# Four edits in a two-layer attention, feed-forward and routed-expert kernel: wider stack loads, an earlier gate product, fewer dummy products, default rows at another place

## The edit

The stacks are loaded by one transfer of 32 partitions for each quad, and not by two of 16; the source pattern repeats the k parts with a step of zero and takes the two overlapping pairs of q parts with a step of one part. The bytes are the same; `STACK_LOADS` counts 8 for 16. GpSimd multiplies the gate by gamma ahead of the last inversion of layer 0, and not after it. The dummy products ahead of the wait for the maximum are 8 for 24, those ahead of the first attention batch 5 for 12. VectorE writes the default rows of batch b-2 in batch b behind the copies `oT<-pv` and `x2T<-misc`, and not those of b-1 ahead of them at the end of batch b; only in the last batch the old place is kept too.

```diff
-STACK_LOADS = 2 * 2 * HPG
+STACK_LOADS = 2 * HPG
...
+            def part_rows(n, par, j, first, count):
+
+                heads = parts_dram[n][par, 0].rearrange("(d h) n -> d (h n)", d=HD)
+                h = j * GROUPS + first
+                return heads[:, h * SEQ:(h + count) * SEQ]
+
             def load_keys(par, first, n, loaded):
-                src = parts_dram[1][par].rearrange("i (d h) n -> (i d) h n", d=HD)
                 for j in range(HPG):
-                    for c in range(2):
-                        at = QUAD * j + c * PARTS * HD
-                        sp.dma_start(stack_k[at:at + PARTS * HD, par, first:first + n, :].bitcast(F32),
-                                     src[:, j * GROUPS + first:j * GROUPS + first + n, :]).then_inc(loaded, 16)
+                    rows_ = part_rows(1, par, j, first, n)
+                    src = bass.AP(rows_.tensor, rows_.offset, [[0, 2], [HEADS * SEQ, PARTS * HD], [1, n * SEQ]])
+                    sp.dma_start(stack_k[QUAD * j:QUAD * (j + 1), par, first:first + n, :].bitcast(F32), src) \
+                        .then_inc(loaded, 16)
...
             def load_queries(par, first, n, loaded):
                 for j in range(HPG):
-                    for c in range(2):
-                        at = QUAD * j + c * PARTS * HD
-                        src = parts_dram[0][par, c:c + PARTS].rearrange("i (d h) n -> (i d) h n", d=HD)
-                        sp.dma_start(stack_q[at:at + PARTS * HD, par, first:first + n, :].bitcast(F32),
-                                     src[:, j * GROUPS + first:j * GROUPS + first + n, :]).then_inc(loaded, 16)
+                    rows_ = part_rows(0, par, j, first, n)
+                    src = bass.AP(rows_.tensor, rows_.offset, [[P * SEQ, 2], [HEADS * SEQ, PARTS * HD], [1, n * SEQ]])
+                    sp.dma_start(stack_q[QUAD * j:QUAD * (j + 1), par, first:first + n, :].bitcast(F32), src) \
+                        .then_inc(loaded, 16)
...
             gate_weights()
-            keep_busy(24)
+            keep_busy(8)
             pe.wait_ge(abs_all_done, 1)
...
                     feed(1)
-                    keep_busy(12)
+                    keep_busy(5)
                     pe.wait_ge(stack_ones_set, 64)
...
                 if prep:
                     copy_x2T(b + 1)
+                if b > 1:
+                    default_rows(b - 2, par)
+                if prep:
                     split(b + 1, 1)
                     split(b + 1, 0)
...
                     weigh(b - 1)
+                if post and is_last(b):
                     default_rows(b - 1, 1 - par)
...
+            def gate_columns():
+
+                pool.wait_ge(setup_copied, 1)
+                pool.wait_ge(columns_loaded, 48)
+                nc.gpsimd.tensor_scalar(gated[:], gateT[:], columns[:, 0:1], None, ALU.mult).then_inc(gated_done, 1)
+
             def layer0(b, par):
+                if is_last(b):
+                    gate_columns()
                 norm_invert(pool, norm_a, b + 1)
...
             batches(pool, layer0)
-            pool.wait_ge(setup_copied, 1)
-            pool.wait_ge(columns_loaded, 48)
-            nc.gpsimd.tensor_scalar(gated[:], gateT[:], columns[:, 0:1], None, ALU.mult).then_inc(gated_done, 1)
```

## What the kernel has to compute

```python
# layer 0: causal attention with one head, then an int8 product with a scale over ALL tokens
x = ln(x + softmax(mask(x@Wq @ (x@Wk).T) * 128**-0.5) @ (x@Wv) @ Wo)
x_scale = max(abs(x).max() / 127, 1e-5)              # one number for all 8 x 512 tokens
x = ln(x + round(x / x_scale) @ W8.T * x_scale * weight_scale + bias)
# layer 1: attention with 16 heads of width 8 (LoRA merged into the weights), then routed experts
x = ln(x + attention16(x) @ Wo1 + bo)
t = layer_norm(x, gamma, beta);  logits = t @ gate.T;  top1 = argmax(logits)
rank = tokens ahead with the same expert;  keep = rank < 256
x = ln(x + keep * softmax(logits)[top1] * expert[top1](t))   # gelu(t @ wi) @ wo
```

## Baseline

| what | value |
|---|---|
| time, median of 3 | 462.2 us (460.97 to 462.98) |
| profiled execution: its own time; its span | 462.96 us; 461.2 us |
| PE, ACT, DVE, POOL busy | 402.1, 305.8, 272.2, 137.6 us |
| layer 1 attention: first score product, last exponential starts | 117.7 us, 388.7 us |
| ACT exponentials of layer 1 (L1645) | 256, 245.7 us busy, 38.0 us idle ahead of them for score products |
| stack transfers for the first step: issue of 8 for k, of 8 for q | from 107.64 for 3.62 us, from 111.30 for 3.65 us |
| granted clock 88 to 92, 92 to 107, 107 to 112, 112 to 118 us | 0.65, 1.00, 0.58, 0.78 |
| granted clock 130 to 388 us | 1.00 |

### One profiled run, no edit

One profiled execution on the slowest core, in us unless ns is written; L12 is line 12 of the kernel. 1 busy time (PEld: TensorE's weight loads), 2 busy tenths in 40 slices (PEclk: granted clock), 3 DMA queues, 4 the chain that ended last, 5 costly groups with the idle time before them and its releaser, 6 DMA issues. The chain is left out here.

```text
span 461.2 us, 9228 instructions
## 1 busy us (share of the span) xinstructions
PE 402.1 (87%) x2944; PEld 202.0 (44%) x2944; DVE 272.2 (59%) x1018; ACT 305.8 (66%) x416; POOL 137.6 (30%) x177
## 2 busy tenths in 40 slices
PE   5999999776689899899899899899898888779990
PEld 4778787554213233233233233233232222567980
DVE  1377776358235568768668668668656345621552
ACT  2666574000589989899799899799798997202320
POOL 7021122120300303522612612612521422540674
PEclk9999999897699999999999999999999999979996
DMA  7593000004769097295295284295295100015850
GB/s 209 116 285 92 23 0 2 1 1 155 143 171 128 2 205 95 71 219 82 98 192 80 96 188 70 101 182 73 84 186 70 34 1 18 13 40 110 234 166 26
DMA packets 38747, 46.83 MB, mean 102 GB/s; under 512 B 8064, under 2 KB 28436, under 8 KB 36896
## 3 DMA queue, kind: packets, MB, share of 16 engines
q1 hardware_dynamic: 36640, 42.99, 43.2%
q0 software_dynamic: 2048, 3.07, 2.0%
HBM read 28.26 MB, written 20.02 MB: 105 GB/s over the span
## 5 line engine op out<-in xcount | busy, mean ns | idle before, releaser
L1645 ACT ACTIVATE probs<-unit 128x1024 f32<-128x1024 f32 x256 | 245.7, 1021 | 41.6 <-PE unit L878 38.0
L917 PE MATMUL pv<-probs,v 128*32 128x512 f32 x1024 | 138.1, 610 | 5.9 <-issue 5.6
L878 PE MATMUL unit<-stack_q,stack_k 32*128 32x512 f32 x512 | 66.4, 502 | 16.9 <-ACT probs L1645 11.8
L878 PEld LDWEIGHTS unit<-stack_q,stack_k 32*128 32x128 f32 x512 | 25.2, 183 | 72.7 <-issue 67.6
L1780 POOL DMA_INDIRECT dispatch<-rows,slot x32 | 32.3, 1008 | 28.4 <-DVE rows L1395 15.4
L571 PE MATMUL unit<-ident,identb 128*128 128x256 bf16 x232 | 34.1, 311 | 3.8 <-DVE slot L1414 2.7
L917 PEld LDWEIGHTS pv<-probs,v 128*32 128x32 f32 x1024 | 20.5, 108 | 37.7 <-issue 26.5
L1762 POOL TENSOR_TENSOR rstd_t<-eps_t,half_power 128x4 f32<-128x4 f32 x8 | 8.5, 1057 | 77.3 <-DVE eps_b L1326 77.3
L571 PEld LDWEIGHTS unit<-ident,identb 128*128 128x128 bf16 x232 | 25.0, 112 | 10.7 <-DVE slot L1414 3.0
L301 POOL TENSOR_SCALAR norm_f_eps<-norm_f_moments 128x4 f32<-128x4 f32 x8 | 1.8, 230 | 93.2 <-DVE norm_f_moments L294 93.2
L1097 DVE TENSOR_REDUCE neg_max<-unit 128x1 f32<-128x128 f32 (+3 forms) x32 | 15.6, 487 | 17.8 <-PE unit L611 16.9
(11 more groups left out here) (212 smaller groups left out, 637.7 us busy)
## 6 DMA issues: line engine op xcount, KB each, us to landing
stack_k<-parts_dram_k SPq DMA_DIRECT2D x56, 128.0 KB, 5.4
stack_q<-parts_dram_q SPq DMA_DIRECT2D x56, 128.0 KB, 8.8
parts_dram_k<-parts_k SPq DMA_DIRECT2D x8, 512.0 KB, 2.8
parts_dram_q<-parts_q SPq DMA_DIRECT2D x8, 512.0 KB, 2.7
dispatch<-empty_row SPq DMA_DIRECT2D x1, 2080.0 KB, 12.2
oT<-in_L_attn_x SPq DMA_DIRECT2D x8, 256.0 KB, 3.7
wi<-in_L_ffn_wi SPq DMA_DIRECT2D x8, 256.0 KB, 3.6
wo<-in_L_ffn_wo SPq DMA_DIRECT2D x8, 256.0 KB, 3.5
```

The source lines that it names most:

```text
L878: last = nc.tensor.matmul(score_bank(par, u, j), stack_k[rows, par, g, mt * P:(mt + 1) * P], stack_q[rows, par, g, :], start=True, stop=no ...
L917: last = nc.tensor.matmul(pv[QUAD * j:QUAD * (j + 1), :], v1[:, par, mt, g * HPG + j, :], probs[:, (2 * v + j // 2) % DEPTH, j % 2, :], st ...
L1645: nc.scalar.activation(probs[:, w % DEPTH, :, :], unit_of(par, w)[:], ACT.Exp).then_inc(exp1_done, 1)
```

## Measured

The edit cost 39.5% of the run time.

| | before | after |
|---|---|---|
| time, median | 462.59 us | 646.88 us |
| ratio to before, 95% interval | | 1.3955 (1.3858 to 1.4053) |
| span of the profiled execution | 461.2 us | 643.1 us |
| granted clock, mean over the span | 0.961 | 0.815 |
| ACT idle ahead of the exponentials, for score products | 38.0 us | 224.8 us |

The kernel became 40% slower; 451.4 us had been forecast. In the profile's page of the kernel before, these are the lines of the 40 slices for PE and the DMA engines, and that of SyncE's DMA queue (packets, MB, share of 16 engines over the span).

A forecast was written before the change was run, and what follows sets the result against it. Three places had their own bounds: TensorE between the layers, transfer issue at attention's start, VectorE's default rows at batch ends. Terms of 5.0, 1.5 and 4.3 us summed to 10.8 us, giving 451.4 us, range 446.5 to 456.5.

The forecast's parts named there:

- stack loads of later batches are off the path: In attention, loading the stacks for later batches was taken to add nothing to the kernel's time; no size given.
- The clock, named as the strongest way to a slower kernel: Fewer dummies might keep the clock low for 45 us more of attention: some 13 us on top, 464.5 us; slower 0.03.
- The gate product: Between the layers, an early gate product and eight dummies start the spread of the maximum near 86.8, 5.0 us sooner.
- The start of attention with eight transfers: First scores come sooner as eight transfers take about 3.7 us less to issue than sixteen; 1.5 us counted as kept.
- The default rows: At batch ends they hold VectorE and delay the pv copy; moving them gains 0.8 us at six boundaries, 4.3 us.

## Afterwards

### Why the prediction was wrong

**Main cause.** The time rose from 462.59 to 646.88 us because every stack load ran on 2 of the 16 DMA engines: share 0.13 and 53 GB/s while a stack was loading, where the kernel before had 1.05 and 192 GB/s. From its issue such a load of 2.1 MB then took 44 us, and TensorE needed it 21 us after the issue, so it stood still in every batch, 23 us in most. What confines a transfer is the first count of its DRAM source, that is the number of steps in the outermost dimension of the pattern that the instruction carries. Four other measurements beside the change show it, all with the same bytes in the stacks and the other edits in place:

| transfers for a whole stack pair | first count of the source | DMA share, GB/s in a load | time |
|---|---|---|---|
| 16 of 16 partitions (the old loads put back) | 16 | 1.06, 194 | 457.69 us |
| 8 of 32 (parts stored twice in DRAM, so that the source is one run) | 32 | 1.01, 238 | 455.03 us |
| 8 of 32 (the same, with a gap in DRAM behind each of the four parts) | 4 | 0.27, 108 | 497.92 us |
| 16 of 16 (old loads, with a gap behind each part) | 2 | 0.13, 54 | 645.08 us |
| 8 of 32 (the change) | 2 | 0.13, 53 | 646.88 us |

Width and number of the transfers do not order this table; the first count does, 2 of 16 and 4 of 16 to within 0.02 of the share. Among the single packets of the traces, two are under way at almost any moment of a load with a count of 2, four with a count of 4 and sixteen with a count of 16 or 32. The Trainium skill has this rule in "DMA: Bandwidth & Descriptors", section "Why a DMA increments its semaphore by 16 and not by 1": the number of engines is the largest k up to 16 that divides the slowest dimension of more than one step of both source and destination. By that rule 2 against 32 partitions gives two engines, 4 gives four and 32 gives sixteen; the shares of the table agree. The Trainium skill, "DMA: Bandwidth & Descriptors", section "Rules for kernel authors", says that an outermost dimension of size c below 16 confines the transfer to at most c engines, and gives a leading zero-stride broadcast as the example. The runs here agree and show that the step does not matter: the q loads had no step of zero, and the load of k and q together still took 41 us from its first 8 KB packet to its last; sources with a mere gap between two parts cost as much.

**The step that failed: "stack loads of later batches are off the path".** The prediction gave no reason for this. It took the loads as unchanged but for their issue, and counted 1.5 us of the 3.7 us of shorter issue as a gain. For the kernel before the step holds: one load was issued from 232.27 us, its last 8 KB packet ended at 250.05, and TensorE came to need it at 253.5, some 3 us of slack. The change made the load itself 41 us long, from first packet to last, where it had been 15.7 us. The source with a first count of 2 stood in the diff and was not priced. This step alone is 189 us: with only the old loads put back the kernel took 457.69 us.

**The clock, named as the strongest way to a slower kernel, was not it.** The prediction feared that fewer dummy products would keep the clock low for 45 us more of attention. The mean clock did fall, from 0.961 to 0.815, but as a consequence: it reads 0.50 in stretches in which TensorE waits for a load (232 to 245 us), and the steps right behind a stall run at half speed (0.80 us for four score products, against 0.51). With the fewer dummies kept and the old loads, the mean clock is 0.965, and the score products were at full speed (0.50 us for four) 8.7 us after the first ones, where the kernel before took 12.1 us.

**The gate product: right in mechanism, a little less in size.** The product that spreads the maximum was forecast 5.0 us sooner, near 86.8; it came at 86.80 in place of 91.79. The fewer dummies have a part in this: 24 of them stood ahead of it before and took 4.31 us. Not all of it lasts. With the old loads the first score product came 3.25 us sooner (114.44 against 117.69). In that trace the maximum itself was ready 0.9 us later than before (87.60 against 86.71), so from the maximum to the first scores 4.1 us were gained. The rest went behind the spread: the clock is 0.57 between 88 and 92 us, the eight dummies there take 1.89 us where they took 1.05, and the transposes stand behind them. This differs from trace to trace: with the sources of one run and of four runs the clock is 1.00 there and the same eight dummies take 1.05 us.

**The start of attention with eight transfers: right in direction, for another source than the change had.** The forecast was 3.7 us less of issue, with first scores sooner by as much and 1.5 us of it kept. With the parts stored twice, so that each source was one run, issue of the first loads fell from 7.3 to 3.8 us, and the first scores came 2.1 us sooner than with sixteen transfers (112.31 against 114.44). Of these, 0.7 us were there before any load (the transposes at 97.03 against 97.75, behind eight dummies at full clock and not at half), which leaves 1.4 us to the loads; the extra stores put off their issue. The medians differ by 2.7 us, with runs that overlap, so how much was kept is not settled. In the change itself issue took 5.2 us and the gain was lost: its first scores came at 117.99, against 117.69 before.

**The default rows: mis-sized.** Forecast was that moving the default rows takes away a wait of 0.8 us at each of six batch ends, 4.3 us in all. With the old loads the wait of TensorE ahead of the output product only went from 0.81 to 0.57 us at the end of batch 2, and over the kernel from 5.6 us in six waits to 3.5 us in five and one of 0.5 us. Before, the default rows did hold VectorE until 223.94 us, but the copy could not have begun at the recorded end of the product either: with VectorE free, it still began 0.81 us behind it, where it had begun 1.04 us behind. The blocking was worth the difference, about 0.24 us at that batch end, and not the whole wait. From the first exponential of layer 1 to the last it took 268.5 us with the rows moved and the old loads, against 270.5 us before; part of these 2.0 us may be the earlier clock.

**The sum.** The forecast was 10.8 us of gain. Without the confined source, the rest gives 6.0 us with sixteen transfers (463.67 to 457.69) and 8.6 us with eight (463.67 to 455.03). The gains were smaller than forecast, and small beside the term that was left out. How the 6.0 us split among gate product, dummies and default rows is read from traces only; none of them was run alone. That the wide loads alone, put into the kernel before, cost as much was not run either.

### What to carry to other kernels

Before a transfer is rewritten to cover more partitions, read its source as the instruction carries it: a leading count of 2 gave 2 DMA engines here, for destinations of 16 and of 32 partitions, and a DMA share that stands at 0.13 (for 4 engines at 0.27) while nothing else moves is the sign of it. Where repeated or overlapping rows are wanted, they can be stored twice in DRAM so that the read is one run: with 0.75 MB more of stores a batch the kernel here was at least no slower than with sixteen transfers and no extra stores (455.03 and 457.69 us). Count the time of a load from its issue to its need, 21 us here, and not by the length of a batch. And an edit of an access pattern has to be priced as a new duration, even if the transfer is off the path by the old one.

### What the runs showed of the hardware that was not expected

- Transfers with a source in two or four runs took longer to issue as well. For the first step they took 0.64 to 0.69 us each (2.67 and 2.57 us for four of 32 partitions, 5.30 us for eight of 16). One run took 0.43 to 0.53 us for 32 partitions (1.71 and 2.10 us for four) and 0.45 us for 16 (3.62 us for eight). So doubling the width at one run cost little or nothing in issue time, and by the form of its source the change lost 1.4 us of the 3.5 us of issue that one run saved.
- One busy DMA engine moved about 26 GB/s (53 by 2, 108 by 4), but sixteen together 192 to 238 GB/s in the stretches above, 12 to 15 GB/s each. From its first 8 KB packet to its last, a whole load of 2.1 MB took 41.0 us on two engines, 21.8 us on four, and on sixteen 15.7 us with narrow transfers (kernel before) and 10.2 us with wide ones. Four engines therefore had about 0.7 of the rate of sixteen with narrow transfers and about half of that with wide ones.
- The same sixteen engines were faster with wide transfers: a packet of 8 KB took 0.60 us (median, 231 to 238 us) against 0.94 us with narrow ones (236 to 245 us before). No run here separates what causes this.
- Four engines of sixteen cost 43 us of the kernel's time (497.92 against 455.03 us), two cost 187 us with narrow transfers (645.08 against 457.69) and 192 us with wide ones (646.88 against 455.03).
